# The first layer's windowed attention, reworked in two halves of the positions

**Profiler page.** How to read it: one execution, slowest core, us unless ns; L and a number is a source line. 1 busy time by engine, 2 the same in 40 slices (tenths; PEclk the granted TensorE clock), 3 DMA queues, 4 the chain that set the end, 5 groups by cost and what they waited for, 6 DMA issues and landing times.

```text
span 2112.8 us, 31850 instructions
## 1 busy us (share of the span) xinstructions
PE 2020.9 (96%) x11786; PEld 1703.2 (81%) x11786; DVE 1487.4 (70%) x2968; ACT 781.9 (37%) x1586; POOL 567.6 (27%) x435
## 2 busy tenths in 40 slices
PE   7859989999989999999999999799999999999998
PEld 2136669999976888888888887689989999999997
DVE  7988856777775666676676777566766666676685
ACT  2130153334344334444444434333434333333333
POOL 0049841011003223222222323222322222232212
PEclk9979979999995999999999999999999999999999
DMA  3010010010002011111101101100101001010001
GB/s 106 0 40 1 3 54 22 23 33 27 4 1 67 26 33 43 36 31 36 43 24 35 48 13 35 36 26 26 43 16 43 26 26 35 24 43 18 24 11 41
DMA packets 26712, 64.66 MB, mean 31 GB/s; under 512 B 5120, under 2 KB 6272, under 8 KB 26560
## 3 DMA queue, kind: packets, MB, share of 16 engines
q1 hardware_dynamic: 25472, 60.53, 9.3%
q10 hardware_dynamic: 1088, 2.10, 0.3%
HBM read 60.52 MB, written 2.10 MB: 30 GB/s over the span
## 4 chain that ended last, share of the span: by engine, by line
PE 87%; DVE 8%; issue 2%; ACT 1%; POOL 1%; DMA 0%; SPq 0%; DVEq 0%; POOLq 0%; ACTq 0%
PE ps_y L354 7%; PE ps_y L356 7%; PE ps_y L355 7%; PE ps_q L354 7%; PE ps_q L355 7%; PE ps_q L356 7%; PE ps_s L633 6%; PE ps_kv L356 6%; PE ps_kv L355 6%; PE ps_kv L354 6%; PE ps_qT L618 3%; DVE prods L1304 3%; PE ps_oT L354 2%; PE ps_oT L356 2%; PE ps_pT L644 2%
## 5 line engine op out<-in xcount | busy, mean ns | idle before, releaser
L1121 POOL TENSOR_TENSOR rnorm<-meansq,mhalf 128x5 f32<-128x5 f32 (+1 forms) x128 | 159.3, 1244 | 964.2 <-DVE meansq L1529 964.2
L1525 DVE TENSOR_REDUCE sumsq<-squares 128x5 f32<-128x640 f32 (+1 forms) x128 | 113.6, 887 | 289.3 <-ACT squares L919 289.3
L354 PE MATMUL ps_kv<-wqkv_hi,hT_hi 128*128 128x256 f32 (+1 forms) x1024 | 290.5, 284 | 5.7 <-DVE qk_hat L1544 5.7
L356 PE MATMUL ps_kv<-wqkv_hi,hT_lo 128*128 128x256 f32 (+1 forms) x1024 | 290.4, 284 | 0.0
L355 PE MATMUL ps_kv<-wqkv_lo,hT_hi 128*128 128x256 f32 (+1 forms) x1024 | 290.0, 283 | 0.0
L758 ACT ACTIVATE oT_hi<-ps_oT 128x512 fp32r<-128x512 f32 (+2 forms) x256 | 118.2, 462 | 441.8 <-PE ps_oT L356 440.6
L354 PE MATMUL ps_y<-wo_hi,oT_hi 128*128 128x512 f32 x608 | 255.5, 420 | 10.5 <-DVE oT_lo L1240 10.4
L354 PE MATMUL ps_q<-wqkv_hi,hT_hi 128*128 128x512 f32 (+1 forms) x640 | 247.6, 387 | 0.0
L355 PE MATMUL ps_q<-wqkv_lo,hT_hi 128*128 128x512 f32 (+1 forms) x640 | 245.9, 384 | 0.0
L356 PE MATMUL ps_q<-wqkv_hi,hT_lo 128*128 128x512 f32 (+1 forms) x640 | 245.9, 384 | 0.0
L356 PE MATMUL ps_y<-wo_hi,oT_lo 128*128 128x512 f32 x608 | 242.2, 398 | 0.0
(11 more groups left out here) (312 smaller groups left out, 4332.8 us busy)
## 6 DMA issues: line engine op xcount, KB each, us to landing
stage<-in_l_qkv SPq DMA_DIRECT2D x64, 384.0 KB, 3.1
stage<-in_l_o SPq DMA_DIRECT2D x36, 512.0 KB, 3.8
stage<-in_l_qkv SPq DMA_DIRECT2D x16, 288.0 KB, 2.8
x<-in_x ACTq DMA_DIRECT2D x4, 512.0 KB, 8.2
ctxn<-in_ctx SPq DMA_DIRECT2D x4, 512.0 KB, 8.8
ctxT<-in_ctxT SPq DMA_DIRECT2D x1, 2048.0 KB, 7.9
out_x<-x SPq DMA_DIRECT2D x8, 256.0 KB, 2.0
stage<-in_f_ar SPq DMA_DIRECT2D x4, 324.0 KB, 2.8
```

Source lines behind the costliest of these rows:

```text
L354: pe.matmul(out, sh, mh, start=(k == 0), stop=False)
L356: last = pe.matmul(out, sl, mh, start=False, stop=(k == n - 1))
L1121: pool.tensor_tensor(rs[:, 0:k], ms[:, 0:k], mhalf[:, 0:k], ALU.pow).then_inc(sem("rnorm"), 1)
L1525: dve.tensor_reduce(ss[:, 0:nq], sq[:, 0:nq * d].rearrange("p (h c) -> p h c", h=nq), AX.X, ALU.add)\
```

**Old kernel.**

| | before |
|---|---|
| median of 3 runs, us | 2114.42 |
| profiled execution, its own time, us | 2114.61 |
| span in the profile, us | 2112.8 |
| mean granted TensorE clock | 0.973 |
| TensorE busy, us (share of span) | 2020.9 (96%) |
| TensorE weight load | 1703.2 (81%) |
| VectorE | 1487.4 (70%) |
| ScalarE | 781.9 (37%) |
| GpSimd | 567.6 (27%) |

**Reference program.**

```python
x = x + _L0_xattn_ref(_layernorm(x, axis=-1), ctx_4096, Wq, bq, Wk, bk, Wv, bv, Wo, bo)
def _L0_xattn_ref(x, cond, Wq, bq, Wk, bk, Wv, bv, Wo, bo):
    HEADS = 8
    WINDOW = 16
    ...
    q = einsum('oc,bct->bot', Wq, x) + bq          # k and v from cond in the same way
    k = jnp.pad(k, ((0, 0), (0, 0), (8, 7)))       # v too
    idx = jnp.arange(T)[:, None] + jnp.arange(W)[None, :]
    k_win = k[:, :, idx].reshape(B, H, hd, T, W)
    v_win = v[:, :, idx].reshape(B, H, hd, T, W)
    dots = jnp.einsum('bhdt,bhdtw->bhtw', qh, k_win) * scale
    attn = jax.nn.softmax(dots, axis=-1)
    out = jnp.einsum('bhtw,bhdtw->bhdt', attn, v_win)
    return einsum('oc,bct->bot', Wo, out) + bo
```

**Change tried.** The positions are cut in two halves of 256 (`NT`). A step of the scores is now one offset of one half: VectorE multiplies six tiles in one instruction, with the queries read from six PSUM banks and their bias added in it, and GpSimd multiplies the other two tiles; eight head-sum matmuls of 256 columns follow. The running maximum becomes one reduction over a half's 16 scores. The first half's subtraction, exponential and parts run among the scores of the second half, and the second half's among the values of the first; GpSimd takes the subtractions. The values go by eight pairs of tiles and half: a step covers two tiles and two offsets with four spread matmuls, each of which contracts over 32 rows alone, one multiplication of 1024 columns on VectorE with overlapping reads of the values, and sums of pairs of 1024 columns on GpSimd. The identity matmuls are eight of 512 columns for each of the first four pairs of tiles, and six for each of the last four, where GpSimd adds once more.

```diff
+NT = D // 2
+ORDER0 = (2, 3, 4, 5, 6, 7, 0, 1)
...
+                for t in range(T):
+                    pe.wait_ge(sem("ln_xn"), t + 1)
+                    if t >= 2:
+                        evicted((12, 13, 15, 10, 14, 11)[t - 2])
+                    out = ps[("y", "oT")[t]][:, :] if t < 2 else ps_q_l0[:, t - 2, :]
+                    pe.matmul(out, w0[:, 0, :], xn[t % 2][:, :], start=True, stop=True).then_inc(sem("l0_mm"), 1)
...
+                def head_sums(n):
+                    bank = ps[("y", "oT")[n % 2]]
+                    if n < 2:
+                        pe.wait_ge(sem("l0_ev"), T + n + 1)
+                        pe.wait_ge(sem("dots_ev"), n - 1)
+                    pe.wait_ge(sem("prod_v"), n + 1)
+                    for k, t in enumerate(ORDER0):
+                        if t == 0:
+                            pe.wait_ge(sem("prod_p"), n + 1)
+                        c = 32 * (t % 4)
+                        moving = qk_p[n % 2][:, t, :] if t < 2 else qk_v[n % 2][:, t - 2, :]
+                        last = pe.matmul(bank[c:c + 32, 0:NT], E0[:, t // 4, :], moving, start=(k < 4), stop=(k >= 4))
+                    last.then_inc(sem("sum_mm"), 1)
...
+                def weight_sum(h):
+                    pe.wait_ge(sem("e_lo"), 2 * h + 2)
+                    pe.wait_ge(sem("e_lo_dve"), 2 * h + 2)
+                    pe.wait_ge(sem("rspread_ev"), 3 * h)
+                    for w in range(W0):
+                        for part in (eh, el):
+                            last = pe.matmul(ps["y"][:, 0:NT], ident_r[:, :], part[:, h, w, :],
+                                             start=(w == 0 and part is eh), stop=(w == W0 - 1 and part is el))
+                    last.then_inc(sem("e_sum"), 1)
+                def spread(j, k):
+                    h, t = j // 4, 2 * (j % 4)
+                    n = j * 8 + k
+                    if n >= 2:
+                        pe.wait_ge(sem("pv"), n - 1)
+                    for part, start in ((eh, True), (el, False)):
+                        for e in range(2):
+                            r = slice(32 * ((t + e) % 4), 32 * ((t + e) % 4) + 32)
+                            last = pe.matmul(ps_spread[:, 2 * (k % 2) + e, :], ETr[r, t + e, :],
+                                             part[r, h, 2 * k:2 * k + 2, :], start=start, stop=not start)
+                    last.then_inc(sem("spread_mm"), 1)
+                def windowsum(j, a):
+                    if a == 0 and j >= 2:
+                        pe.wait_ge(sem("o_l0"), j - 1)
+                    if a == 2 and j >= 4:
+                        pe.wait_ge(sem("quad"), j - 3)
+                    else:
+                        pe.wait_ge(sem("pair"), j * 4 + a + 1)
+                    end = a == (3 if j < 4 else 2)
+                    for u in range(2):
+                        last = pe.matmul(ps[("s", "pT")[j % 2]][:, :], ident[:, :],
+                                         psumd[a % 2][:, :, u, :], start=(a == 0 and u == 0), stop=(end and u == 1))
+                    last.then_inc(sem("windowsum_mm"), 1)
+                def rec_spread(j):
+                    h, t = j // 4, 2 * (j % 4)
+                    pe.wait_ge(sem("rec_lo"), h + 1)
...
+                        for part, start in ((rech, True), (recl, False)):
+                            last = pe.matmul(ps["y"][:, e * NT:(e + 1) * NT], ETr[:, t + e, :], part[h][:, :],
+                                             start=start, stop=not start)
+                    last.then_inc(sem("rspread_mm"), 1)
...
+                pe.wait_ge(sem("dots_ev"), 2 * W0)
+                weight_sum(0)
+                for j in range(T):
+                    for k in range(8):
+                        spread(j, k)
+                        if k == 0 and j > 0:
+                            windowsum(j - 1, 2)
+                        elif k == 2 and 0 < j <= 4:
+                            windowsum(j - 1, 3)
+                        elif k == 3 and j == 3:
+                            weight_sum(1)
+                        elif k == 4:
+                            windowsum(j, 0)
+                        elif k == 5 and j > 0:
+                            out(j - 1)
+                        elif k == 6:
+                            windowsum(j, 1)
+                        elif k == 7:
+                            rec_spread(j)
+                windowsum(T - 1, 2)
+                pe.wait_ge(sem("pv"), 8 * T)
...
+                def dots_out(n):
+                    act.wait_ge(sem("sum_mm"), n + 1)
+                    copy(dots[:, n // W0, n % W0, :], ps[("y", "oT")[n % 2]][:, 0:NT]).then_inc(sem("dots_ev"), 1)
+                def exp_hi(h, c):
+                    w = slice(4 * c, 4 * c + 4)
+                    act.wait_ge(sem("e_sub"), 4 * h + c + 1)
+                    act.activation(dots[:, h, w, :], dots[:, h, w, :], ACT.Exp, scale=float(S // H0) ** -0.5)\
+                        .then_inc(sem("e_exp"), 1)
+                    act.wait_ge(sem("e_exp"), 4 * h + c + 1)
+                    copy(eh[:, h, w, :], dots[:, h, w, :]).then_inc(sem("e_hi"), 1)
+                def rec_hi(h):
+                    act.wait_ge(sem("rec"), h + 1)
...
+                for n in range(2 * W0):
+                    dots_out(n)
+                    if n == 4:
+                        act.wait_ge(sem("small_in"), SMALL)
+                        copy(ident_r[:, :], ident[:, :]).then_inc(sem("e_cast"), 1)
+                    if W0 + 5 <= n < W0 + 9:
+                        exp_hi(0, n - W0 - 5)
+                rec_hi(0)
+                exp_hi(1, 0)
+                rspread_out(0)
+                for c in range(1, 4):
+                    exp_hi(1, c)
+                rspread_out(1)
+                rspread_out(2)
+                rec_hi(1)
+                rspread_out(3)
+                rspread_out(4)
+                cut_experts(F0, (0, 1))
+                rspread_out(5)
+                cut_experts(F0, (2, 3))
+                rspread_out(6)
+                rspread_out(7)
...
+            def products(n):
+                h, w = n // W0, n % W0
+                if n >= 2:
+                    pool.wait_ge(sem("sum_mm"), n - 1)
+                pool.tensor_tensor(qk_p[n % 2][:, :, :], q0[:, :, h * NT:(h + 1) * NT],
+                                   K0[:, 0:2, w + h * NT:w + (h + 1) * NT], ALU.mult).then_inc(sem("prod_p"), 1)
+            def less_max(h, c):
+                w = slice(4 * c, 4 * c + 4)
+                pool.wait_ge(sem("max_l0"), h + 1)
+                sub(dots[:, h, w, :], dots[:, h, w, :], mx0[:, h, :].unsqueeze(1).to_broadcast([P, 4, NT]))\
+                    .then_inc(sem("e_sub"), 1)
+            def e_lo(h, c):
+                w = slice(4 * c, 4 * c + 4)
+                pool.wait_ge(sem("e_hi"), 4 * h + c + 1)
+                sub(el[:, h, w, :], dots[:, h, w, :], eh[:, h, w, :].bitcast(F32)).then_inc(sem("e_lo"), 1)
+            pool.wait_ge(sem("pads"), 2)
+            pool.wait_ge(sem("l0_ev"), T + 2)
+            for n in range(2 * W0):
+                products(n)
+                if W0 + 3 <= n < W0 + 7:
+                    less_max(0, n - W0 - 3)
+                elif W0 + 9 <= n < W0 + 11:
+                    e_lo(0, n - W0 - 9)
+            summed = lambda j, a: 4 * j + a + 1 if j < 4 else 16 + 3 * (j - 4) + a + 1
+            def pair_sum(j, a):
+                pool.wait_ge(sem("pv"), j * 8 + 2 * a + 2)
+                if a >= 2:
+                    pool.wait_ge(sem("windowsum_mm"), summed(j, a - 2))
+                elif 0 < j <= 4 or a == 0 and j > 0:
+                    pool.wait_ge(sem("windowsum_mm"), summed(j - 1, a + 2))
+                k = (j * 8 + 2 * a) % 4
+                pool.tensor_tensor(psumd[a % 2][:, :, :, :], pv_prod[k][:, :, :, :], pv_prod[k + 1][:, :, :, :], ALU.add)\
+            for j in range(T):
+                for a in range(4):
+                    pair_sum(j, a)
+                    if j == 0:
+                        less_max(1, a)
+                    elif j == 1 and a % 2:
+                        e_lo(1, a // 2)
+                if j >= 4:
+                    pool.wait_ge(sem("pair"), j * 4 + 4)
+                    pool.tensor_tensor(psumd[0][:, :, :, :], psumd[0][:, :, :, :], psumd[1][:, :, :, :], ALU.add)\
+                        .then_inc(sem("quad"), 1)
+                if j in (5, 6):
+                    cut_experts(F0, ((0, 1), (2, 3))[j - 5])
...
+                def products(n):
+                    h, w = n // W0, n % W0
+                    if n >= 2:
+                        dve.wait_ge(sem("sum_mm"), n - 1)
+                    dve.scalar_tensor_tensor(qk_v[n % 2][:, :, :], ps_q_l0[:, :, h * NT:(h + 1) * NT], b0[:, 0:1],
+                                             K0[:, 2:T, w + h * NT:w + (h + 1) * NT], ALU.add, ALU.mult)\
+                        .then_inc(sem("prod_v"), 1)
+                def window_max(h):
```

(136 more changed lines are left out.)

213 lines of the change are left out of this document (48 added, 165 removed).

**Forecast.** VectorE was to set most score steps and GpSimd the last value pairs, with TensorE no longer the bound. Values beginning 28 us earlier, less 5 given back, put the end some 22 us earlier: 2092 us, between 2078 and 2107.

**Outcome.** Change in run time: +1.8%.

The changed kernel takes 2149.43 us (median of 4 runs, 2148.44 to 2150.39) where the kernel before took 2113.64 us on the same chip. The ratio is 1.018, with a 95% interval of 1.0161 to 1.0199: 36 us slower, where 22 us faster had been forecast.

The account below looks back on a forecast made before the run.

Parts of the forecast that it names:

- Scores and softmax: Stages ahead of the values: scores end near 108 us, values begin at 115 instead of 143, 28 us earlier.
- A product of six tiles: Scores: VectorE's 1536 columns from PSUM take 1.75 us a step against GpSimd's 1.28; 26 such steps, 46 us.
- The first reduction over 4096 columns: Among the scores: a reduction of 4096 columns adds about 4.3 us.
- two low parts: Among the scores: two low parts add 2.5 us.
- A step in which GpSimd also had softmax work: Six score steps with 1024 softmax columns on GpSimd as well: 3.85 us together, 23 us in all.
- The second reduction: Between scores and values: runs side by side with 32 matmuls of weight sums, about 7 us.
- the step that failed: Values: no longer bound by TensorE; the stage takes 121 us against 116 before, giving back 5 us.
- the last four pairs of tiles: Values, second half of the positions: 13.2 us each, since five GpSimd operations are 12.9 us.
- The first four: Values, first half of the positions: pairs of 20.6, 15.4, about 14 and 18 us, the fourth holding the second weight sum.
- the 32-row form: Values: spread matmuls on separate rows expected to overlap, as four head-sum matmuls on separate columns did in 1.05 us.
- The way to a slower kernel that had been named: VectorE products at 2.8 us a step, 28 us more; 32-row matmuls not overlapping, 8 more: 2128 us; slower given 0.05.

**Why the prediction was wrong.**

The forecast was 2092 us, 22 us faster, from a sum of stages; the kernel took 2149.4, 36 us slower than the 2113.6 of before.

**Scores and softmax: right in their sum, with terms mis-sized.** The scores were to end near 108 us and the values to begin at 115; they ended at 109.6 and the values began at 117.0, against 143.4 before. A product of six tiles took 1.81 us (1.75 forecast). The first reduction over 4096 columns took 7.1 us where 4.3 had been put, and two low parts 5.7 where 2.5 had been put. A step in which GpSimd also had softmax work took 3.4 us and not 3.85. The second reduction, for which about 7 us had been left, took 7.3. That the sum came out within 2 us is in part luck, since terms put too low and too high offset each other.

**Values: the step that failed.** The prediction put the last four pairs of tiles, in the second half of the positions, at 13.2 us each, because five GpSimd operations are 12.9, and the whole stage at 121 us. It took each engine's busy time in a pair and let the longest set the pace. That asks that the engines run beside each other, and in the last four pairs they did not: TensorE's instructions are executed in order, and the identity matmul on GpSimd's second-level sum stood ahead of spreads that VectorE and GpSimd needed to go on. The last four pairs took 99.3 us and not 52.8; that is 46.5 us of the miss. The first four took 80.6 and not 68 (the third alone 22.2 where 14 had been put). The stage took 179.9 us, 58.9 more than forecast, and the whole miss is 57.4 (2149.4 less 2092).

**The main cause** of the 36 us is that wait for the second-level sum, and the low TensorE clock that follows it. With the second-level sums taken out, and two identity matmuls more for each of the last four pairs in their place, the kernel took 2106.2 us, 43 us less, and the last four pairs took 56.8 us instead of 99.3. The sixth pair shows how the two share it. It took 27.5 us in the changed kernel and 14.8 without the second-level sums. With 18 filler matmuls in the gaps behind the fifth, sixth and seventh pairs, so that the wait stayed and the clock over the fifth and sixth pairs was 0.99, it took 19.8: some 8 us of the 12.7 are the clock, and some 5 the wait with the sum itself. That kernel took 2129.2 us. With the wait moved behind three more spread steps the kernel took 2130.2 us: TensorE's first gap shrank from 4.9 to 1.3 us, but GpSimd then waited for its two buffers, and the clock of 200 to 275 us was 0.74, where it had been 0.67.

A second-level sum need not cost this: the kernel before has two for each tile, and its matmuls waited for them for 0.4 us in the whole stage. It has four buffers for its pair sums, and not two, and each sum there is half as wide; the changed kernel with more buffers was not tried.

The prediction had no term for the clock. Before, it was 0.97 over the values and 1.00 from 175 to 250 us, with TensorE busy for 73.3 of those 75 us. After, the spreads of two tiles run side by side (0.46 us for four matmuls against 0.93 over 128 rows) and TensorE stands at each second-level sum; it was busy for 55.0 of 75 us (200 to 275 us), and the clock of those 75 us was 0.67. The Trainium skill, page "TensorE: Matmul & The Clock Gate", section "HAM oscillation — how this bites in real kernels", says of waits for DMA that, where the compute between them is short, they set the clock back on every iteration. The trace agrees for waits on another engine: after the gaps of 4.9 us the four identity records take 3.78 us and not 1.98.

**Rows matter too.** With the spreads over 128 rows the kernel took 2129.5 us although each spread took twice the time; with 32-row spreads of that same doubled length it took 2161.9. The values took 161.9 and 197.8 us, at clocks of 1.00 and 0.85 from 117 to 194 us. The prediction counted the 32-row form as a saving only. How gap and rows together set the clock is not settled by these runs: 32-row spreads with 128-row identity matmuls between them, and waits of at most 1.4 us, kept 1.00.

**The way to a slower kernel that had been named** was a slow VectorE product of 2.8 us and 32-row matmuls that do not overlap. Neither occurred. The kernel was slower by a third way, and the chance of 0.05 for slower was too low: three engines that were each 85 to 100% busy before, tied in a ring of two and four buffers, deserved more doubt.

**What is left.** Without the second-level sums the kernel is 0.3% faster than before (ratio 0.9972, 0.9955 to 0.9989), not the forecast 1%. The stage then takes 137.5 us. In its third pair TensorE stands for 2.8 us at a pair sum of GpSimd, which has fallen behind with its softmax low parts, and the clock is 0.50 from 160 to 170 us; that pair takes 22.0 us where 14 had been forecast. The first takes 24.7 where 20.6 had been. What these would take without the interleaved softmax was not tried.

**What to carry to other kernels.**

Where an engine that executes in order gets a wait for the end of a chain through other engines, the work that feeds that chain must stand in front of it. A sum of busy times holds only if no such wait is left; walk through every border of the loop once to see. Making TensorE's work cheaper in a stage where it was full can turn it into an engine with gaps, and its clock then belongs in the sum: ask what a pair costs if the clock falls (here 27.5 us at a clock of 0.62 against 19.8 at 0.99, with the same waits). A second-level sum on a slower engine that saves two matmuls of about 1 us each is no gain if it puts 2.35 us into the chain that they wait for.

**What was not expected of the hardware.**

- The clock fell after spread steps of 32-row matmuls with one pause of 0.65 us, and was held after the same steps with 128-row matmuls of the same length and a pause of 0.82 us: 0.65 against 1.00 from 115 to 120 us, with TensorE busy for 3.44 and 3.45 us. Over 200 to 275 us it was 0.67 with 32-row spreads side by side, 0.77 with 32-row ones in a row and 0.86 with 128-row ones. In the last four pairs without second-level sums, where TensorE's longest wait for GpSimd was 1.4 us, 32-row spreads side by side had 1.00.
- Four 32-row matmuls of 512 columns, on two row groups, took 0.46 us when they came back to back, four over 128 rows 0.93.
- A maximum over 16 scores that lie 256 elements apart took 7.05 and 7.33 us for 4096 elements, 1.8 ns an element; products from PSUM took 1.2.
- A subtraction of 1024 columns on VectorE, with both operands in SBUF, took 1.21 us while GpSimd was idle (at 102.42 us). It took 4.46 us (at 96.31) when it began just after the first of four GpSimd products in a row. Where it began together with a GpSimd sum (154.71), it took 1.21 us again, and the sum 3.48 us where a pair sum takes 2.46 in the mean. The products from PSUM took 1.22 us beside a busy GpSimd. The Trainium skill, page "GPSIMD Engine Reference", section "1. Specifications", lists the SBUF interfaces as shared with VectorE, with contention for VectorE instructions with two SBUF inputs; with that the trace agrees:

```profile
96.12 5.60 POOL L1176 TENSOR_TENSOR prods_p<-q_l,k_padded 128x512 f32<-128x512 f32 x4
96.31 4.46 DVE L1276 TENSOR_TENSOR hT_lo<-dots,hT_hi 128x1024 fp32r<-128x1024 f32 x1
...
102.42 1.21 DVE L1276 TENSOR_TENSOR hT_lo<-dots,hT_hi 128x1024 fp32r<-128x1024 f32 x1
...
154.71 1.21 DVE L1276 TENSOR_TENSOR hT_lo<-dots,hT_hi 128x1024 fp32r<-128x1024 f32 x1
```

The sum that began with the last of them, from the chain of waits:

```profile
154.71 3.48 POOL prod_pair L1208
```

This is also part of why the values began at different times in kernels that are the same up to there: the two low parts took 3.8 us together where the values began at 112.9 to 113.6 us, and 5.7 to 6.7 where they began at 114.9 to 117.4.
